# Cross-attention blocks: probabilities turned by VectorE squares and copies instead of TensorE transposes

### What is the reference?

```python
def attn(xq, xc, Wq, Wk, Wv, Wo, bo):
    q = (xq @ Wq).reshape(B, N, 16, 64); k = (xc @ Wk)...; v = (xc @ Wv)...
    attn = softmax(einsum("bnhd,bshd->bhns", q, k) * 64 ** -0.5, axis=-1)
    return einsum("bhns,bshd->bnhd", attn, v).reshape(B, N, 1024) @ Wo + bo
x = attn(ln(x, g1, b1), ln(x, g1, b1), Wq1, Wk1, Wv1, Wo1, bo1) + x
x = attn(ln(x, g2, b2), context, Wq2, Wk2, Wv2, Wo2, bo2) + x
h, gate = split(ln(x, g3, b3) @ Wff1 + bff1, 2)
x = h * gelu(gate, approximate=False) @ Wff2 + bff2 + x
```

### What does the change do?

For all batch entries but the last of each cross-attention, the probabilities are no longer transposed by TensorE. VectorE transposes 32x32 squares in SBUF, one instruction for a unit, and when the four units of a batch entry are done, the SP queue issues SBUF-to-SBUF copies that put each square in its place: 16 copies of 32 partitions for a self-attention batch entry, 12 for a cross-attention one. The ring of `pt` becomes two batch entries. Weighing the values now comes 8 to 12 steps after a batch entry's first unit (before: 5 and 7). The exponentials no longer accumulate their row sums; GpSimd adds the two halves of each row, VectorE reduces the rest one step later, and the reciprocals and the normalizing move one step later with it. The copies of V and of the weighed values out of PSUM move from VectorE to ScalarE. The w items sit in a ring of fewer columns, those of cross-attention are made three in a step, close before their use. The closing step of a layer is two steps later. The diff, cut to its core:

```diff
-VRING, PRING = 2, 4
+VRING, PRING = 3, 4
 IBANKS = 3
 WARM_UP = 20
-
-EXP_LAG, T_LAG, PV_LAG, Y_LAG = 1, 3, 4, 5
+SQUARE = 32
+SQUARES = P // SQUARE
+
+EXP_LAG, RECIP_LAG, T_LAG = 1, 2, 3
+MOVE_LAG = UPB - 1 + T_LAG
...
-CLOSING = LAYER_UNITS + FC
-
-FF_ROWS_AT = (UNITS + 23, CLOSING - 2, CLOSING + 1)
+CLOSING = LAYER_UNITS + 6
+
+FF_ROWS_AT = (UNITS + 28, CLOSING - 2, CLOSING + 1)
...
-            self.rows(cross - 9, L, 1, 0)
             self.products(cross - 10, L, 1, 0)
             self.products(cross - 5, L, 1, 1)
-            self.rows(cross + 6, L, 1, 1)
-            for a in range(CROSS.w_items):
-                self.put(cross - 6 + a // 2, ("w", L, 1, 0, a))
-                self.put(cross + 8 + a // 2, ("w", L, 1, 1, a))
+            for g in range(CROSS.groups):
+                start = cross + g * CROSS.G * UPB
+                self.rows(start - 4, L, 1, g)
+                for a in range(CROSS.w_items):
+                    self.put(start - 3 + a // 3, ("w", L, 1, g, a))
 
...
-                        self.put(base + n * UNITS + b * UPB + half, ("v", L, n, b, half))
+                        self.put(base + n * UNITS + b * UPB + 1 + half, ("v", L, n, b, half))
...
+def by_pe(n, b):
+
+    return n == 1 and b == B - 1
+
+
+def pair_lags(n, b):
+
+    if n == 1 and b == B - 1:
+        return 8, 9
+    if n == 1 and b in (B - 3, B - 2):
+        return 10, 11
+    return 10, 12
+
+
+PAIR_AT = {L * PERIOD + n * UNITS + b * UPB + pair_lags(n, b)[pair]: (L, n, b, pair)
+           for L in range(LAYERS) for n in range(2) for b in range(B) for pair in range(2)}
+
+
+def pair_at(S):
+
+    return PAIR_AT.get(S)
...
         v_sb = sb("v_sb", [P, VRING, INNER])
         probs = sb("probs", [P, PRING, HG, P])
         nmax = sb("nmax", [P, PRING, HG])
+        halves = sb("halves", [P, 2, HG, P // 2])
         rsum = sb("rsum", [P, PRING, HG])
         rrec = sb("rrec", [P, PRING, HG])
-        pt = sb("pt", [P, PRING, HG * P])
+        sq = sb("sq", [P, 2, SQUARES, HEADS, SQUARE])
+        pt = sb("pt", [P, 2, SQUARES, HEADS, SQUARE])
...
+        def moved_by(ab):
+
+            return 16 * SQUARES * sum(PHASES[bb // B % 2].squares for bb in range(ab % 2, ab + 1, 2)
+                                      if not by_pe(bb // B % 2, bb % B))
+
...
+            def move_squares(L, n, b):
+
+                ab = att_batch(L, n, b)
+                slot, squares = ab % 2, PHASES[n].squares
+                sp.wait_ge(squares_turned, turn_no(ab * UPB + UPB - 1, False))
+                if ab >= 2:
+                    sp.wait_ge(pv, 2 * (ab - 2) + 2)
+                for j in range(squares):
+                    rows = min(SQUARE, (PHASES[n].J - j * SQUARE + 15) // 16 * 16)
+                    for i in range(SQUARES):
+                        sp.dma_start(pt[j * SQUARE:j * SQUARE + rows, slot, i], sq[i * SQUARE:i * SQUARE + rows, slot, j]).then_inc(moved[slot], 16)
+
...
+                unit = unit_at(S - T_LAG)
+                if unit and unit[3] == UPB - 1 and not by_pe(*unit[1:3]):
+                    move_squares(*unit[:3])
...
+            def add_halves(L, n, b, q, k):
+
+                half = PHASES[n].JP // 2
+                pool.wait_ge(exps, k + 1)
+                if n == 1 and UPB * b + q < PRING:
+
+                    nc.gpsimd.memset(probs[:, k % PRING, :, J_CTX:CROSS.JP], 0.0).then_inc(pad_zero, 1)
+                    pool.wait_ge(pad_zero, L * PRING + UPB * b + q + 1)
+                if k >= 2:
+                    pool.wait_ge(row_sums, k - 1)
+                nc.gpsimd.tensor_tensor(halves[:, k % 2, :, 0:half], probs[:, k % PRING, :, 0:half],
+                                        probs[:, k % PRING, :, half:2 * half], ALU.add).then_inc(halves_s, 1)
+
             for S in STEPS:
-                unit = unit_at(S - EXP_LAG)
+                unit = unit_at(S - RECIP_LAG)
                 if unit:
...
                     split(*piece)
+                unit = unit_at(S - EXP_LAG)
+                if unit:
+                    add_halves(*unit)
...
-                if L and n == 0 and b == 0 and q == 0:
+                if turn_no(k, True) > 1:
+                    pe.wait_ge(pt_s, turn_no(k, True) - 1)
+                if L and q == 0:
                     pe.wait_ge(resid, residual_no(L - 1, 2, B - 1) + 1)
-                if k:
-
-                    pe.wait_ge(pt_s, k)
                 for t in range(HG):
                     ins = nc.tensor.transpose(tr_ps[0:J, t * P:(t + 1) * P], probs[:, k % PRING, t, 0:J], ident[:])
                 ins.then_inc(turned, 1)
...
-            def weigh_values(L, n, b, q, k):
+            def weigh_values(L, n, b, pair):
 
                 J, ab = PHASES[n].J, att_batch(L, n, b)
-                pe.wait_ge(pt_s, k + 1)
-                if k > 1:
-                    pe.wait_ge(ot_s, k // 2)
-                if L and n == 0 and b == 0 and q == 1:
+                m = 2 * ab + pair
+                if by_pe(n, b):
+                    pe.wait_ge(pt_s, turn_no(ab * UPB + 2 * pair + 1, True))
+                else:
+                    pe.wait_ge(moved[ab % 2], moved_by(ab))
+                if m:
+                    pe.wait_ge(ot_s, m)
+                if L and n == 0 and b == 0 and pair == 0:
                     pe.wait_ge(resid, residual_no(L - 1, 2, B - 1) + 1)
-                pe.wait_ge(item_out, done("v", L, n, b, q // 2))
-                for u in (k - 1, k):
-                    h0 = HG * (u % UPB)
-                    for t in range(HG):
-                        col = (u % 2 * HG + t) // 2 * P
-                        ins = nc.tensor.matmul(ot_ps[DH * (t % 2):DH * (t % 2) + DH, col:col + P],
-                                               v_sb[0:J, ab % VRING, (h0 + t) * DH:(h0 + t + 1) * DH],
-                                               pt[0:J, u % PRING, t * P:(t + 1) * P], start=True, stop=True)
+                pe.wait_ge(v_out, out_of("v", L, n, b, pair))
+                for t in range(2 * HG):
+                    h = 2 * HG * pair + t
+                    ins = nc.tensor.matmul(ot_ps[DH * (t % 2):DH * (t % 2) + DH, t // 2 * P:(t // 2 + 1) * P],
+                                           v_sb[0:J, ab % VRING, h * DH:(h + 1) * DH],
+                                           pt[0:J, ab % 2, :, h, :], start=True, stop=True)
                 ins.then_inc(pv, 1)
 
...
                     turn_probs(*unit)
-                unit = unit_at(S - PV_LAG)
-                if unit and unit[3] % 2:
-                    weigh_values(*unit)
-                unit = unit_at(S - Y_LAG)
+                if pair_at(S):
+                    weigh_values(*pair_at(S))
+                pair = pair_at(S - 1)
...
+                if kind == "v":
+                    _, L, n, b, half = it
+                    ab, J = att_batch(L, n, b), PHASES[n].J
+                    act.wait_ge(item_made, m + 1)
+                    if ab >= VRING:
+
+                        act.wait_ge(pv, 2 * (ab - VRING) + half + 1)
+                    nc.scalar.copy(v_sb[0:J, ab % VRING, half * PS_BANK:(half + 1) * PS_BANK], src[0:J, :]).then_inc(v_out, 1)
...
-                    act.wait_ge(turned, k - PRING + 1)
+                    wait_probs_free(act, k - PRING)
                 for t in range(HG):
                     ins = nc.scalar.activation(probs[:, k % PRING, t, 0:ph.J], sc_ps[k % 2][:, t * ph.JP:t * ph.JP + ph.J],
-                                               ACT.Exp, bias=nmax[:, k % PRING, t:t + 1], scale=1.0,
-                                               accum_out=rsum[:, k % PRING, t:t + 1])
+                                               ACT.Exp, bias=nmax[:, k % PRING, t:t + 1], scale=1.0)
                 ins.then_inc(exps, 1)
 
             def copy_turned(L, n, b, q, k):
-                J = PHASES[n].J
-                act.wait_ge(turned, k + 1)
-                if k >= PRING:
-
-                    act.wait_ge(pv, k // 2 - 1)
-                nc.scalar.copy(pt[0:J, k % PRING, :], tr_ps[0:J, :]).then_inc(pt_s, 1)
+                J, ab = PHASES[n].J, att_batch(L, n, b)
+                act.wait_ge(turned, turn_no(k, True))
+                if ab >= 2:
+
+                    act.wait_ge(pv, 2 * (ab - 2) + 2)
+                nc.scalar.copy(pt[0:J, ab % 2, :, HG * q:HG * (q + 1), :].rearrange("p i t c -> p t i c"),
+                               tr_ps[0:J, :].rearrange("p (t i c) -> p t i c", t=HG, c=SQUARE)).then_inc(pt_s, 1)
+
+            def copy_weighed(L, n, b, pair):
+
+                m = 2 * att_batch(L, n, b) + pair
+                act.wait_ge(pv, m + 1)
+                if m >= 2:
+                    act.wait_ge(y_half, m - 1)
+                nc.scalar.copy(ot[:, pair, :, :], ot_ps[:].rearrange("p (c n) -> p c n", n=P)).then_inc(ot_s, 1)
 
...
                 unit = unit_at(S - T_LAG)
-                if unit:
+                if unit and by_pe(*unit[1:3]):
                     copy_turned(*unit)
+                if pair_at(S):
```

(168 more changed lines are left out.)

11 lines of the change are left out of this document (5 added, 6 removed).

### What does the profiler show before the change?

One profiled execution on the slowest core, in us unless ns is written; L12 is line 12 of the kernel. 1 busy time (PEld: TensorE's weight loads), 2 busy tenths in 40 slices (PEclk: granted clock), 3 DMA queues, 4 the chain that ended last, 5 costly groups with the idle time before them and its releaser, 6 DMA issues.

```text
span 450.0 us, 10622 instructions; the slowest of 8 cores (448.2 to 450.0 us)
## 1 busy us (share of the span) xinstructions
PE 440.8 (98%) x3668; PEld 390.7 (87%) x3668; DVE 317.8 (71%) x780; ACT 332.5 (74%) x1343; POOL 170.7 (38%) x219
## 2 busy tenths in 40 slices
PE   5999999999999999999999999999999999999997
PEld 5888888888889988888989889888889899888887
DVE  3888677787677676855878677768776777576564
ACT  3697877888878877886368787787888788878822
POOL 2455554332335444431223445433423332534320
PEclk9899999999999999999999999999999999999999
DMA  8900000002001002000022000000100000000001
GB/s 207 289 8 0 2 2 1 0 3 95 1 10 39 2 1 96 1 1 2 1 82 84 1 2 1 1 1 2 48 1 2 1 2 2 0 2 1 0 3 48
DMA packets 4661, 11.81 MB, mean 26 GB/s; under 512 B 1344, under 2 KB 1856, under 8 KB 4608
## 3 DMA queue, kind: packets, MB, share of 16 engines
q1 hardware_dynamic: 4608, 11.13, 8.1%
HBM read 10.61 MB, written 0.52 MB: 25 GB/s over the span
## 4 chain that ended last, share of the span: by engine, by line
PE 93%; DVE 3%; DMA 2%; POOL 1%; issue 0%; SPq 0%; ACT 0%; DVEq 0%
PE ot_ps L635 14%; PE y_ps L653 12%; PE tr_ps L619 12%; PE it_ps L499 11%; PE it_ps L501 9%; PE it_ps L500 9%; PE sc_ps L499 7%; PE sc_ps L500 6%; PE sc_ps L501 6%; PE tr_ps L668 2%; PE ot_ps L668 2%; DMA x<-in_x 2%; PE it_ps L542 1%; PE it_ps L519 1%; DVE xn L872 1%; DVE w_lo L802 1%
## 5 line engine op out<-in xcount | busy, mean ns | idle before, releaser
L486 POOL TENSOR_TENSOR probs<-probs,rrec 128x308 f32<-128x308 f32 (+1 forms) x128 | 111.5, 871 | 217.7 <-DVE rrec L907 217.3
L755 ACT ACTIVATE probs<-sc_ps,nmax 128x128 f32<-128x128 f32 (+1 forms) x512 | 171.7, 359 | 4.1 <-DVE nmax L883 3.8
L755 ACT ACTIVATION_READ_ACCUMULATOR probs<-sc_ps,nmax 128x1 f32 x512 | 111.3, 217 | 0.0
L802 DVE TENSOR_TENSOR w_lo<-it_ps,w_hi 128x312 fp32r<-128x312 f32 (+1 forms) x128 | 74.5, 585 | 46.4 <-ACT w_hi L729 45.3
L729 ACT CAST w_hi<-it_ps 128x312 fp32r<-128x312 f32 (+1 forms) x128 | 65.3, 511 | 51.1 <-PE it_ps L501 49.8
L766 ACT COPY pt<-tr_ps 77x512 f32<-77x512 f32 (+1 forms) x128 | 75.9, 593 | 21.6 <-PE tr_ps L619 20.8
L883 DVE TENSOR_REDUCE nmax<-sc_ps 128x4 f32<-128x308 f32 (+1 forms) x128 | 73.6, 575 | 16.8 <-PE sc_ps L501 16.8
L619 PE MATMUL tr_ps<-ident,probs 128*128 128x128 f32 (+1 forms) x512 | 77.0, 272 | 0.0
L635 PE MATMUL ot_ps<-pt,v_sb 128*64 128x128 f32 (+1 forms) x1024 | 70.0, 279 | 0.0
L619 PEld LDWEIGHTS tr_ps<-ident,probs 128*128 128x128 f32 (+1 forms) x512 | 63.1, 143 | 6.4
L653 PE MATMUL y_ps<-wo_sb,ot 128*128 128x128 f32 x512 | 67.6, 275 | 0.0
(11 more groups left out here) (90 smaller groups left out, 688.1 us busy)
## 6 DMA issues: line engine op xcount, KB each, us to landing
raw<-in_wqk SPq DMA_DIRECT2D x4, 512.0 KB, 5.2
wo_sb<-in_wo SPq DMA_DIRECT2D x4, 512.0 KB, 8.3
raw<-in_wqk SPq DMA_DIRECT2D x4, 448.0 KB, 8.6
hid<-in_wv SPq DMA_DIRECT2D x2, 512.0 KB, 6.1
raw<-in_w SPq DMA_DIRECT2D x2, 512.0 KB, 3.5
hid<-in_wv SPq DMA_DIRECT2D x2, 384.0 KB, 7.1
f_sb<-in_w SPq DMA_DIRECT2D x1, 512.0 KB, 13.6
bo_bc<-in_bo SPq DMA_DIRECT2D x1, 384.0 KB, 12.5
```

The costliest lines, as they stand in the source:

```text
L486: nc.gpsimd.tensor_tensor(pr, pr, rrec[:, k % PRING, :].unsqueeze(2).to_broadcast([P, HG, J]), ALU.mult).then_inc(probs_normed, 1)
L755: ins = nc.scalar.activation(probs[:, k % PRING, t, 0:ph.J], sc_ps[k % 2][:, t * ph.JP:t * ph.JP + ph.J], ACT.Exp, bias=nmax[:, k % PRING, ...
L802: nc.vector.tensor_tensor(w_lo[:, w_slot(g), cols], src[:, 0:ph.HI * ph.GJ], w_hi[:, w_slot(g), cols].bitcast(F32), ALU.subtract).then_inc ...
```

### How long did it take before?

| What | before |
|---|---|
| Median of the timed runs | 453.07 us |
| Profiled execution, span of the slowest core | 450.0 us |
| TensorE (PE) busy | 440.8 us (98%) |
| VectorE (DVE) busy | 317.8 us (71%) |
| ScalarE (ACT) busy | 332.5 us (74%) |
| GpSimd (POOL) busy | 170.7 us (38%) |
| Chain that ended last | PE 93%, DVE 3%, DMA 2%, POOL 1% |
| of it: transposes of probabilities (`tr_ps`) | 12% |
| 20 to 54 us, in layer 0's self-attention | PE 33.83, DVE 26.69, ACT 28.11, POOL 17.98 of 34.00 us |
| Main DMA queue | 4608 packets, 11.13 MB, 8.1% of 16 engines |
| Granted TensorE clock | 0.996 to 1.000 on all cores |

### Faster or slower?

The edit cost 11.1% of the run time.

The kernel after the change takes 503.27 us (median of 4 runs, 502.34 to 504.28), against 453.10 us before (452.85 to 453.18): a ratio of 1.1109, 95% interval 1.1095 to 1.1124. It is 50 us slower, where 420 us were forecast. The profiled execution took 504.28 us, its span was 502.5 us. Medians and ratios are of a kernel's fast runs; one slower run of 4 in experiment 7 and one of 10 in experiment 4 are left out.

What follows compares the result with a forecast made beforehand. The prediction took TensorE to bound the kernel, with VectorE becoming the bound in self-attention after the change. It summed 453 - 16 (self-attention) - 21 (cross-attention) + 4 (drains) = 420 us, range 402 to 442 us.

Steps and rivals of the forecast that it cites:

- TensorE bounds the kernel, and 52.8 us of transposes leave it: Whole kernel: TensorE, 98% busy, is the bound; 120 of 128 units lose transposes of 0.44 us, 52.8 us.
- The saving is whole only if no other engine becomes the bound: Self-attention: VectorE (11.8 us) passes TensorE (11.6), a batch entry ends at 12.4 us, and 16 save 16 us.
- VectorE's new work is 4.0 us for a batch entry: Self-attention: four square transposes at some 0.6 us and four sums at some 0.4 us add 4.0 us on VectorE.
- The copies hide: 16 issues at 0.43 us: SP queue: 16 issues, 6.9 us, fit inside a batch entry's 12 us and the four steps before weighing.
- The strongest way to end slower: SP queue: 16 copies over 0.9 us each, batch entry 15 us, kernel about 480 us; chance of slower 0.10.
- ScalarE gets lighter: ScalarE: it loses the reads of its accumulators and gets lighter despite the added copies; no size given.
- The longer drains cost 2 us each: Two longer drains: each costs some 2 us, together 4 us added to the time.
- Cross-attention saves 21 us: Cross-attention: VectorE's operations are shorter, TensorE stays the bound, and 14 batch entries save about 1.5 us each, 21 us.

Runs made afterwards that it cites:

- experiment 7: Kernel after the change, with GpSimd adding the halves directly behind normalizing and ahead of the step's small jobs: 478.38 us, 1.0565 of the kernel before.
- experiment 4: Kernel after the change, with the row sums left out (no halves on GpSimd, no reduction on VectorE): 454.45 us, 1.0028 of the kernel before.

### Why was the prediction wrong?

The main cause of the slowdown is the place of the new row sums in GpSimd's order of work. The row sums used to be a by-product of ScalarE's exponentials. The change has GpSimd add the halves of each row last in its step, and VectorE wait for them first in its next. Moving that one instruction to the front of GpSimd's step, with the same work and the same copies, took the kernel from 503.3 to 464.1 us, 39 of the 50 us that the change lost. Moving it only ahead of the small jobs of a step (deviations, bias, splits of weights) gave 478.4 us. So, by difference, 25 us are steps in which those jobs wait for the end of VectorE's step with the halves behind them, and 14 us are the steady ring: normalizing (1.04) and halves (0.70) on GpSimd, then sum, squares and reciprocal on VectorE with the signals between them (1.2) follow one another, 2.94 us for a unit. With nothing but the new row sums put into the kernel before, it took 483.2 us with the halves last and 460.8 us with them first.

Point by point. "Both limits gone" is the kernel with the halves first and four copies for a batch entry in place of 16 or 12, with the same bytes; it took 443.6 us, but leaves squares out of their place, so it tells of time alone.

- *TensorE bounds the kernel, and 52.8 us of transposes leave it.* The bound was read rightly, and the work did leave. But TensorE's busy time fell by only 17.8 us, from 440.8 to 423.0, since the mean granted clock of the profiled core fell from 0.996 to 0.935, and time at the lower level stretches the work that is left: 16 matmuls that took 1.02 us took 2.00 at 1.2 GHz, after TensorE had waited 4.56 us for copies. 6.5% of the span of 502.5 us is 33 us, an estimate that covers most of the missing 35. The Trainium skill ("TensorE: Matmul & The Clock Gate", What's actually happening) has the same rule, a throttled default state that activity releases. With both limits gone TensorE was still busy 413.6 us, 27 less than before, at a mean clock of 0.941. With the transposes made a second time in that kernel, the clock was 0.989 to 1.000 and the time 478.0 us: TensorE was busy only 36.6 us more for 52.8 us of work. Filled gaps explain a part of that, as the time at 1.2 GHz fell from 24 to 7 us on the slowest cores. But the slowest core of the kernel with both limits gone had also been granted 0.81 in five stretches of 75.5 us together, which cost it some 14 us (an estimate, 0.19 of 75.5) and began while TensorE was fully busy. The kernel with the second transposes ran on another chip and had none, and the cause of these stretches stays open.
- *The saving is whole only if no other engine becomes the bound, and in self-attention VectorE does, so that a batch entry ends at 12.4 us and 16 of them save 16 us.* This is the step that failed. It compared sums of busy time of VectorE and TensorE and left out GpSimd, whose new addition (83.3 us) was not in the sum, and the order in which the two depend on each other. Busy sums bound a step from below; a ring through two in-order engines is longer than either's work. In the trace no unit in the steady stretches of self-attention is shorter than 2.93 us, while before a light one took 2.2. There TensorE had used the light steps to make up for heavy ones of 4.3 us and more. From first to first row maxima the first self-attention took 114.1 us (before 103.8), 97.1 us with the halves first. Its size was off too: the prediction had a batch entry take 13.4 us before, but 103.8 us for eight are 13.0. With both limits gone the two self-attentions took 100.7 and 99.2 us, 12.5 for a batch entry and close to the forecast 12.4, against 103.8 and 104.1 before: 8 us saved and not 16. In that kernel's profile the mean clock over 30 to 110 us, most of the first of them, was 0.88.
- *VectorE's new work is 4.0 us for a batch entry.* It measured 4 x (0.70 + 0.42) = 4.5 us. Too small a miss to matter.
- *The copies hide: 16 issues at 0.43 us.* Wrong. An issue took 0.63 us with its gap and the last one landed 2.0 us later, 12 us behind the last squares. For the last batch entry of self-attention the four steps between are units of cross-attention, 8.6 us at their shortest (2.15 each). TensorE waited 19.8 us for them. Four copies in place of 16 or 12 gave 10 us back alone (492.8 us) and 20 us once the halves came first (464.1 to 443.6 us).
- *The strongest way to end slower: copies of over 0.9 us each set the batch entry, about 480 us.* The side of the outcome was right there, the mechanism wasn't: with four copies the kernel was still at 492.8 us.
- *ScalarE gets lighter.* It did, from 332.5 to 295.7 us.
- *The longer drains cost 2 us each.* With both limits gone, the time from the last unit's row maxima to the next layer's first was 39.8 us (before 34.3), and the tail 35.2 us (29.9): over 5 us each. Why was not tried; one difference is that the closing step lies two steps later.
- *Cross-attention saves 21 us.* With both limits gone its two passes, over 31 units each, took 76.7 and 74.3 us against 80.3 before: 10 us saved.

How much of the remaining distance to 420 us is the clock and how much the drains was not separated by a run. In the profile of the kernel with both limits gone TensorE is 27 us less busy and 21 us more idle than before, which is its whole gain of 6 us in span.

### What carries over to other kernels?

Before work is handed to an engine off the critical path, write down for one step what each in-order engine waits for first and issues last, and add up every ring that closes through two of them: the longest of these sums, not the busy shares, bounds the step. A producer for another engine's first instruction belongs at the front of its own queue, ahead of jobs that wait for that engine's step end; here that alone was worth 39 us. And where work taken off TensorE leaves it waiting, part of the gain goes back through its clock, here some 33 us of 52.8.

### What did the runs show of the hardware?

An SBUF-to-SBUF copy of 32 partitions of 2 KB holds the issuing queue for 0.59 us where a copy of 512 KB from HBM at the start of the kernel took 0.42 us; the longest took 2.0 us. With four copies of 128 partitions in their place, each held it as long (a median of 0.60 us), so that the queue's time went by the number of copies and not by their bytes. A transpose of 128x512 float32 by 32x32 squares takes 701 ns on VectorE, more than a row maximum over as many elements out of PSUM (657 ns). The reads of ScalarE's accumulators had summed to 111.3 us before, but with the row sums alone moved away ScalarE's busy time fell only from 332.5 to 292.9 us: most of a read overlaps the exponentials beside it.
